# Four batch items in flight instead of two, side chains spaced over other items' blocks, no filler matmuls

**Trace summary.** How to read it: one execution, slowest core, us unless ns; L and a number is a source line. 1 busy time by engine, 2 the same in 40 slices (tenths; PEclk the granted TensorE clock), 3 DMA queues, 4 the chain that set the end, 5 groups by cost and what they waited for, 6 DMA issues and landing times.

```text
span 2655.2 us, 50445 instructions
## 1 busy us (share of the span) xinstructions
PE 2420.3 (91%) x16700; PEld 1718.0 (65%) x16700; DVE 1469.1 (55%) x3337; ACT 1269.4 (48%) x3490; POOL 579.6 (22%) x596
## 2 busy tenths in 40 slices
PE   1998999999899899999979989999998988999998
PEld 0676666776677566676657756667666766667765
DVE  4665345665567334675436733457646763447653
ACT  3553345554555234654445523355445542355543
POOL 0442002330234000342014400034202430003410
PEclk9998789999999877999989987799989997889999
DMA  9011000110011000010001100001000110000110
GB/s 349 19 64 37 1 1 1 45 46 16 5 45 60 9 1 1 13 57 29 11 4 46 59 9 1 1 13 57 29 9 5 60 45 9 1 1 13 57 37 5
DMA packets 20166, 84.26 MB, mean 32 GB/s; under 512 B 2491, under 2 KB 6853, under 8 KB 13318
## 3 DMA queue, kind: packets, MB, share of 16 engines
q1 hardware_dynamic: 19910, 80.97, 9.1%
HBM read 68.38 MB, written 12.58 MB: 30 GB/s over the span
## 4 chain that ended last, share of the span: by engine, by line
issue 77%; POOL 22%; POOLq 0%; PE 0%; DMA 0%; SPq 0%; DVE 0%; ACT 0%; ACTq 0%
POOL pr L1257 20%; POOL rstd L1263 2%; POOLq L1255 0%; DMA pr<-in_pads 0%; PE ps_x L624 0%; POOLq L1262 0%; PE ps_x L731 0%; PE ps_x L664 0%; PE ps_x L596 0%; ACT side L971 0%; ACT ft L977 0%; PE ps_x L598 0%; PE ps_x L597 0%; PE ps_x L717 0%; DVE ht L1157 0%
## 5 line engine op out<-in xcount | busy, mean ns | idle before, releaser
L1007 ACT ACTIVATE pr<-ps_s,negmax 128x256 f32<-128x256 f32 x1024 | 476.9, 473 | 471.6 <-DVE negmax L1192 471.1
L1257 POOL TENSOR_TENSOR pr<-pr,rden 128x512 f32<-128x512 f32 x512 | 525.2, 1044 | 796.9 <-DVE rden L1216 796.9
L1220 DVE COPY pt<-ps_w 128x512 f32<-128x512 f32 x512 | 351.0, 685 | 169.7 <-PE ps_w L874 166.0
L1192 DVE TENSOR_REDUCE negmax<-ps_s 128x2 f32<-128x512 f32 x512 | 349.6, 684 | 119.4 <-PE ps_s L797 119.4
L874 PE MATMUL ps_w<-ident,pr 128*128 128x128 f32 x2048 | 328.1, 284 | 35.2 <-DVE pt L1220 31.3
L1263 POOL TENSOR_TENSOR rstd<-ve,cols 128x2 f32<-128x2 f32 x80 | 55.1, 689 | 1265.3 <-DVE ve L1105 1265.3
L1018 ACT ACTIVATE pr<-ps_s 128x512 f32<-128x512 f32 (+1 forms) x384 | 194.8, 560 | 272.5 <-PE ps_s L855 272.1
L874 PEld LDWEIGHTS ps_w<-ident,pr 128*128 128x128 f32 x2048 | 234.6, 143 | 126.1 <-issue 65.8
L797 PE MATMUL ps_s<-qk 64*128 64x256 f32 x2048 | 292.8, 405 | 2.0 <-ACT qk L1038 2.0
L893 PE MATMUL ps_o<-pt,v 128*64 128x256 f32 x2048 | 284.0, 399 | 2.1 <-DVE ot L1224 2.1
L797 PEld LDWEIGHTS ps_s<-qk 64*128 64x128 f32 x2048 | 177.6, 187 | 59.8 <-issue 41.3
(11 more groups left out here) (172 smaller groups left out, 3996.1 us busy)
## 6 DMA issues: line engine op xcount, KB each, us to landing
qk_ring<-qk_scratch SPq DMA_DIRECT2D x24, 1024.0 KB, 5.4
wo_ring<-in_wo SPq DMA_DIRECT2D x17, 512.0 KB, 3.4
wv_ring<-wv_scratch SPq DMA_DIRECT2D x8, 1024.0 KB, 4.7
qk_scratch<-qk_ring SPq DMA_DIRECT2D x6, 1024.0 KB, 10.0
wv_ring<-wv_scratch SPq DMA_DIRECT2D x8, 768.0 KB, 5.3
qk_ring<-qk_scratch SPq DMA_DIRECT2D x8, 768.0 KB, 7.8
v<-in_wq SPq DMA_DIRECT2D x3, 512.0 KB, 7.8
qk_scratch<-qk_ring SPq DMA_DIRECT2D x2, 768.0 KB, 14.8
```

The source lines that it names most:

```text
L1007: last = act.activation(weights(u, ab)[:, t, :], scores_bank(u, ab)[:, t, :], ACT.Exp, bias=negmax[:, u % SM_N, ab, t:t + 1], accum_out=de ...
L1192: dve.tensor_reduce(negmax[:, u % SM_N, ab, :], scores_bank(u, ab)[:, :, :], AX.X, ALU.max, negate=True).then_inc(max_ready.sem, 1)
L1220: dve.tensor_copy(turned(u, ab)[:, :], ps_t).then_inc(pt_ready.sem, 1)
L1257: pool.tensor_tensor(w[:, :, :], w[:, :, :], over_den.unsqueeze(2).to_broadcast([P, NT, S]), ALU.mult).then_inc(pn_ready.sem, 1)
```

**Starting point.**

| | before |
|---|---|
| median of 3 runs | 2664.19 us (2656.74 to 2668.57) |
| the profiled execution | 2656.99 us, span 2655.2 us |
| TensorE matmuls busy | 2420.3 us, 91% of the span |
| VectorE busy | 1469.1 us, 55% |
| ScalarE busy | 1269.4 us, 48% |
| GpSimd busy | 579.6 us, 22% |
| mean granted TensorE clock | 0.927 of full speed |

**Task.**

```python
# layers 0 and 2 (heads 16 x 64)
x = _attn(_ln(x, g1, b1), _ln(x, g1, b1), Wq1, Wk1, Wv1, Wo1, bo1) + x
x = _attn(_ln(x, g2, b2), context, Wq2, Wk2, Wv2, Wo2, bo2) + x
x = _geglu_ff(_ln(x, g3, b3), Wp, bp, Wf, bf) + x
# layer 1 (heads 16 x 8): causal self attention, cross attention, gelu feed-forward, each after a layer norm
# layer 3 (heads 16 x 8): cross attention of x, layer norm, gelu feed-forward, x + out
```

**Modification.**

- Four items in flight (`SLOTS = 4`) over two rounds, all written out straight, without the hardware loop.
- Unit `u` runs in step `u`: no step is left without a pair of heads. The links of a side chain are put `HOP = 2` slots apart, and the `q`, `k`, `v` projections at fixed distances ahead of the block that needs them.
- `stream` and its calls are gone.
- `v`, `qs`, `ks` and the input buffers are two each, shared by items of the same parity; `xn`, `x3` and the statistics tiles get a second copy. A held auxiliary PSUM bank is now also kept for `h`.
- Weight reloads happen once for each phase of four items.

```diff
-SLOTS = 2
-ROUNDS = 2
-TURNS = B // SLOTS // ROUNDS
+SLOTS = 4
+ROUNDS = B // SLOTS
...
-WAITING = {"h": 5, "gate": 5, "ff": 5, "f": 5, "q": 3, "k": 3}
-STEADY = 2
+HOP = 2
...
-    def normed(p, s, at, ln, source):
-        x = put(at, "xn", p=p, s=s, of=source["kind"])
-        h = put(at + 1, "h", s=s, ln=ln, x=x)
-        return put(at + 2, "ht", s=s, h=h), at + 3
+    def normed(s, at, ln, source, hop=HOP, **kw):
+        x = put(at + hop, "xn", s=s, of=source["kind"], **kw)
+        h = put(at + 2 * hop, "h", s=s, ln=ln, x=x)
+        return put(at + 2 * hop + 1, "ht", s=s, h=h), at + 3 * hop + 1
...
+        for kind, j, early in (("k", 0, 10), ("q", 0, 8), ("k", 1, 6), ("q", 1, 4), ("v", 0, 3), ("v", 1, 1)):
+            assert c <= at - early
+            put(at - early, kind, p=p, s=s, j=j, h=ht)
...
-    for b, (p, s) in enumerate(BLOCKS):
-        now = max(now, ready[p, s])
-        for k in range(PAIRS):
-            step[b * PAIRS + k] = now + k
-        now += PAIRS
-        after_phase(p, s, 2 * (now + 3))
-    pieces.sort(key=lambda q: q["slot"])
+    for p, s in BLOCKS:
+        after_phase(p, s, first[p, s] + PAIRS - 1)
+    pieces.sort(key=lambda q: (q["slot"], {"ht": 0, "h": 2}.get(q["kind"], 1)))
...
-    return pieces, step
+    return pieces, {u: u for u in range(UNITS)}
...
-                def stream(bank, n):
-                    for _ in range(n):
-                        pe.matmul(bank, ident_r[:, :], w_up[0][:, 0, 0:512], start=True, stop=True)
...
-                    if q["slot"] // 2 in UNIT_AT or kind not in WAITING or q["before"] is None:
-                        await_inputs(q)
-                    else:
-                        await_inputs(q, sources=False)
-                        stream(bank[:, :], WAITING[kind])
-                        await_inputs(q, bank=False)
+                await_inputs(q)
...
                     if pair % 2 == 0:
-                        await_output_bank(group_of(u))
-                        stream(ps_o[:, :], STEADY)
                         return
-                    stream(ps_o[:, :], STEADY)
                     pe.wait_ge(*exp_ready.after((u, 1)))
...
+                await_output_bank(group_of(u))
...
-            with act.Fori(0, TURNS) as turn:
-            with dve.Fori(0, TURNS) as turn:
-            with pool.Fori(0, TURNS) as turn:
```

More of the change, by code:

```diff
@@ L119 @@
 LN_FF = {0: 2, 1: 5, 2: 8, 3: 9}
+HOP = 2
 def plan():
-    pieces, step, ready = [], {}, {}
+    pieces = []
+    first = {(p, s): PAIRS * b for b, (p, s) in enumerate(BLOCKS)}
     def put(slot, kind, **kw):
@@ L399, in build @@
         wo_in = sem("wo_in")
-        out_done = sem("out_done")
+        out_done = [sem(f"out_done{i}") for i in range(2)]
         units = list(range(UNITS))
@@ L539, in _ @@
             sp.sem_inc(wv_in, 16)
[L540 to L555, removed]
+            load_inputs(2)
+            load_inputs(3)
+            for r in range(ROUNDS):
+                for i in range(4):
+                    n = 4 * r + i
+                    p = r * NP + BIGS[i]
+                    if n + 1 < 4 * ROUNDS:
                         nxt = (i + 1) % 4
-                        p = r * NP + BIGS[i]
-                        sp.wait_ge(*aux_ready.after(find("v", p=p, s=SLOTS - 1, j=3)["id"], turn))
+                        sp.wait_ge(*aux_ready.after(find("v", p=p, s=SLOTS - 1, j=3)["id"]))
                         sp.wait_ge(wv_out[i], 32)
@@ L571, in _ @@
                         sp.dma_start(f32(qk_ring[i % 2][0:w, 1, :, :]), qk_dram[gi][0:w, 1, :, :]).then_inc(qk_in[i % 2], 16)
-                        sp.wait_ge(*aux_ready.after(find("y", p=p, s=SLOTS - 1)["id"], turn))
+                    if n + 1 < 4 * ROUNDS:
+                        sp.wait_ge(*aux_ready.after(find("y", p=p, s=SLOTS - 1)["id"]))
                         sp.dma_start(wo_ring[:, :, :], a[f"wo{nxt}"]).then_inc(wo_in, 16)
[L575 to L589, removed]
+                    if n == 0:
+                        load_inputs(4)
+                        load_inputs(5)
+                for s in range(SLOTS):
+                    sp.wait_ge(*dve_side.after((find("f", p=r * NP + NP - 1, s=s)["id"], "x")))
+                    sp.dma_start(out[r * SLOTS + s], x3[s % 2][:, :, :]).then_inc(out_done[s % 2], 16)
+                    if r == 0 and s < 2:
+                        load_inputs(6 + s)
+            for i in range(2):
+                sp.wait_ge(out_done[i], 16 * B // 2)
+            for i in range(2):
+                sp.wait_ge(xin[i], 48 * (B // 2))
+            sp.wait_ge(qk_in[0], 16 + 32 * (2 * ROUNDS - 1))
+            sp.wait_ge(qk_in[1], 16 + 32 * (2 * ROUNDS - 1))
+            sp.wait_ge(wv_in, 16 * 4 * ROUNDS)
+            sp.wait_ge(wo_in, 16 * 4 * ROUNDS)
         @block.tensor
@@ new lines, in source, with source_made, await_inputs @@
+            def source(q):
+                p, s = q["p"], q["s"]
+                if q["kind"] == "q" or PHASES[p][1]:
+                    return ht[s], D
+                return ct[s], C
+            def source_made(q):
+                p, s = q["p"], q["s"]
+                if q["kind"] == "q" or PHASES[p][1]:
+                    return q["h"]["id"], "lo"
+                return find("in", p=p // NP * NP, s=s)["id"], "clo"
+            def await_inputs(q, sources=True):
+                kind, before = q["kind"], q["before"]
+                by_dve, by_act = [], []
+                if before is not None:
+                    if before["kind"] == "h":
+                        by_dve.append((before["ht"]["id"], "lo"))
+                    elif before["kind"] in ("y", "f"):
+                        by_dve.append((before["id"], "x"))
+                    elif before["kind"] in ("up", "q", "k", "odt"):
+                        by_dve.append((before["id"], dve_parts(before)[-1]))
+                    else:
+                        by_act.append((before["id"], act_parts(before)[-1]))
+                if sources:
+                    if kind == "h":
+                        by_dve.append((q["x"]["id"], "x" if q["ln"] is None else "xn1"))
+                    elif kind in ("gate", "up", "ff"):
+                        by_dve.append((q["h"]["id"], "lo"))
+                    elif kind == "f":
+                        for one in q["ffs"]:
+                            if one["kind"] == "up":
+                                by_dve.append((one["id"], "1"))
+                            else:
+                                by_act.append((one["id"], "1"))
+                    elif kind == "oT":
+                        by_dve.append((find("odt", p=q["p"], s=q["s"], g=QUADS - 1)["id"], "oq"))
+                    elif kind == "y":
+                        by_act.append((find("oT", p=q["p"], s=q["s"])["id"], "oT"))
+                    elif kind in ("q", "k", "v"):
+                        by_dve.append(source_made(q))
+                if by_dve:
+                    pe.wait_ge(*dve_side.after(dve_side.last(by_dve)))
+                if by_act:
+                    pe.wait_ge(*act_side.after(act_side.last(by_act)))
@@ new lines, in bias_row, with out_projection @@
+            def bias_row(o, name, stop=True):
+                i = ROWS[name]
+                r = 32 * (i % 4)
+                return pe.matmul(o, ones[r:r + 1, :], rows[r:r + 1, i // 4, :], start=False, stop=stop)
+            def out_projection(q, part):
+                p, s = q["p"], q["s"]
+                groups = [g for g in GROUPS if g[:2] == (p, s)]
+                start, end = (len(groups) * k // Y_PARTS for k in (part, part + 1))
+                if part == 0:
+                    await_inputs(q, sources=False)
+                    pe.wait_ge(wo_in, 16 * (big_number(p) + 1))
+                pe.wait_ge(*o_kept.after(groups[end - 1]))
+                w = wo_ring
+                for t in range(NT):
+                    o = ps_x[q["bank"]][:, t * D:(t + 1) * D]
+                    for g in range(start, end):
+                        last = pe.matmul(o, ot[:, g, t * P:(t + 1) * P], w[:, g, :],
+                                         start=(g == 0 and t == 0), stop=False)
+                    if part == Y_PARTS - 1:
+                        last = bias_row(o, f"yo{p % NP}", stop=(t == NT - 1))
+                return last
@@ new lines, in scores @@
+            def scores(u):
+                if u >= 1:
+                    pe.wait_ge(*exp_ready.after((u - 1, 0)))
+                pe.wait_ge(*qk_kept.after(u))
+                both = qk[BIG_UNITS.index(u) % QK_N]
+                for t in range(NT):
+                    for ab in range(2):
+                        r = 64 * ab
+                        last = pe.matmul(scores_bank(u, ab)[:, t, :], both[r:r + 64, 0, t * P:(t + 1) * P],
+                                         both[r:r + 64, 1, :], start=True, stop=True)
+                last.then_inc(s_ready.sem, 1)
@@ new lines, in score_rows @@
+            def score_rows(u, i):
```

(253 more changed lines are left out.)

870 lines of the change are left out of this document (271 added, 599 removed).

**Effect.** Change in run time: +5.6%.

The change made the kernel slower: a median of 2812.28 us (2805.26 to 2817.61, 4 runs) against 2663.29 us (2656.74 to 2668.57), a ratio of 1.0559 with a 95% interval of 1.052 to 1.0598. The profiled execution took 2805.26 us.

What follows compares the result with a forecast made beforehand. TensorE was taken to bound the kernel, busy 2420 of 2655 us. Saving 188 us in the small phases and some 40 us outside them, 2664 - 228 gave about 2440 us, range 2250 to 2640 us.

Steps and rivals of the forecast that it cites:

- TensorE bounds the kernel, and the small phases are where the change acts.: Whole kernel: TensorE matmuls busy 2420 of 2655 us; big phases nearly full, small phases (layers 1 and 3) with 30 us idle.
- about 40 us had been forecast outside the small phases: Outside the small phases: half as many phase changes and no turn of the loop give some 40 us.
- With no empty step and side work in every step TensorE should stay fed, so its clock decides.: Small phases: TensorE kept fed, so the granted clock sets the time; full-speed work 852 us where 1280 us are spent.
- The wait that the prediction did price: Shift matmuls waiting 0.32 us for VectorE's maximum even behind streams; part of the streams' time comes back as waiting.
- A mean clock of about 0.78 in the small phases.: Small phases: mean clock, or equal loss by waiting, of about 0.78 gives 1092 us, 188 us less than 1280.
- The forecast's 852 us of work in 1280 us: Small-phase windows over four rounds: about 213 us each round at full speed without streams, 852 us in all, where 1280 are spent.
- The streams as a cost of 192 us: Filler matmuls cost 152.8 + 39.1 = 192 us, 48 us a round, subtracted from the small windows' work.
- The way to the slower side: Small phases stay at low clock: 1704 us, 424 more, about 3050 us total; chance 0.13 for slower by over 0.5%.

**Why the prediction was wrong.**

The main cause of the measured outcome: without the filler matmuls (streams) and with the side work spaced out, TensorE runs the small-head phases mostly at the low level of its clock. The granted clock in the stages of these phases (the small stages) fell from between 0.77 and 0.98 to between 0.56 and 0.67. The 16192 matmuls that both kernels share take 2550.4 us instead of 2228.4 us, 322 us more; the streams that went gave back 191.9 us, and idle time rose by 18.2 us. These three make up, as they must, the whole difference of the two spans: 322.0 - 191.9 + 18.2 = 148.3 = 2803.5 - 2655.2 us. Both halves of the change have to be undone to get the time back: with two streams a step alone put back the kernel took 2791.09 us (1.0512 times the kernel before), with the side work alone bunched again, as the kernel before had it, 2839.67 us (1.0664), with both 2677.53 us (1.0047).

Point by point:

- **"TensorE bounds the kernel, and the small phases are where the change acts."** Right. The big stages fell by 70 us in all, from 1535 to 1465 us, where about 40 us had been forecast outside the small phases (some side work changed stages, so this is no clean gain). The small stages decided: 1056 us before, 1271 us after.
- **"With no empty step and side work in every step TensorE should stay fed, so its clock decides."** The clock did decide, but the first half failed: idle time went from 234.9 to 253.1 us. Besides the set-up, what is left are waits at single pieces of side work: 32.0 us in 16 waits of the output projection behind VectorE's work on a `q` projection, and 28.3 us in 11 waits of feed-forward matmuls behind ScalarE's activation in the feed-forward. The wait that the prediction did price, of the shift matmuls behind VectorE's maximum, stayed small without the streams: 3.2 us in all, after 3.9 us before.
- **"A mean clock of about 0.78 in the small phases."** This is the step that failed and turned the sign. Weighted over the small stages it was 0.61. At that clock their busy time was 1162 us, and with 109 us idle they took 1271 us. The 0.78 was to hold the loss by waiting too; counted so, 1162 x 0.61 = 709 us of work at full speed in 1271 us is 0.56. (The forecast's 852 us of work in 1280 us came from windows that held parts of big phases; the small stages themselves took 1056 us. With 709 us, a clock of 0.78 would still have been a gain, 1056 - 909 = 147 us, so this did not turn the sign.) The guess of 0.78 held that a dense TensorE would mostly keep the high level even without the streams. The trace of before had a warning that the prediction quoted and then priced too low: the clock had fallen just after TensorE had been busy for 4.00 of 4 us. After the change it stayed at the low level for 198 us in a row with TensorE busy for 185 us of them.
- **The streams as a cost of 192 us.** Their own time was counted as a cost, and what they gave back to all other matmuls only as a risk. Taking all of them out of the kernel before made it slower, 2734.26 us or 1.0303 times its time: 191.9 us of streams saved, 241.5 us more for the shared matmuls (2469.9 - 2228.4), 32.4 us more idle.
- **The way to the slower side.** It was named: the clock stays low in the small phases, with about 3050 us if it did so everywhere and hardly a gain at a mean of 0.65. It got a chance of 0.13, and it is what happened, at a mean of 0.61. That the time was 2812 us and not 3050 us is the share of the small stages that still ran at the high level: at 0.50 their 709 us of work would have taken 1418 us instead of 1162 us.
- **Not seen at all: the spacing.** It was counted only as a gain. The two effects are not a sum. With side work spaced, two streams a step cost 179.1 us and gave the shared matmuls 158.3 us back (2550.4 - 2392.1): 2791.09 us, within the noise the time of the change itself. With side work bunched, they cost 154.0 us and gave 295.1 us back (2567.1 - 2272.0), and the time fell from 2839.67 to 2677.53 us.

What of this is argued, not shown: why streams and bunching need each other. In the changed kernel with streams back and side work bunched, the clock came back in one stretch just behind twelve projection matmuls that were followed by two streams (571 to 574 us), and low stretches in the first layer 1 lasted at most 31 us; with streams and spaced work they lasted up to 116 us, with bunched work and no streams up to 126 us. Which of the two edits of the bunching matters, the distance of the chain's links or the place of the projections, was not tried apart. Four items in flight, with streams and bunched work as before, brought no gain: 1.0047 (1.0016 to 1.0077), the small stages about 94 us longer than before and the big ones 79 us shorter. Without streams and with bunched work in both, the changed kernel is slower than the kernel before, 1.0664 against 1.0303, and the difference is clock again. What in the rest of the layout does this (32 steps of one phase in a row instead of 16, or no empty steps) stays open.

**What to carry to other kernels.**

Before matmuls without use are taken out, look at the granted clock of the stage that they are in. Price them by what the useful matmuls take with and without them, not by their own busy time: in the kernel before, 191.9 us of filler saved 241.5 us of other work and some idle time. With the filler kept, an evenly spread schedule was not safe either: the changed kernel took 1.0512 times the old time with its side work spaced and 1.0047 with it bunched. After re-spacing work, compare busy time times clock per stage with the old kernel's: if that is equal and the time is not, it is the clock and not the work.

**What the runs showed of the hardware.**

- A TensorE that the profile shows busy does not have to be at the high clock level. In the changed kernel with the filler streams put back and the side work left spaced, it was busy for 37.84 of 38 us with a granted clock of 0.50 throughout, within a low stretch of 116 us (busy by a profile in which the ends of matmuls are modelled). The Trainium skill (TensorE: Matmul & The Clock Gate, "Why this matters for your kernels") advises to keep TensorE continuously busy to get the high level and to avoid idle gaps to hold it; by that rule this stretch would have risen, and the trace does not agree.
- Once there, the low level could last: with the matmuls of the small phases one after the other it held for up to 198 us in the changed kernel, 21 us in the kernel before, and 150 us in the kernel before without its streams.
- The same 16192 matmuls took between 2228.4 and 2567.1 us of busy time, at mean granted clocks of 0.927 and 0.802, by what stood between them and in which order.
